# Cross-attention and gated low-rank layer: the first two steps in another order, with the first context turned by TensorE

## The chip, the cores and the metric

The kernel runs on one core of a Trainium2 chip. The metric is the device time of one execution in microseconds (us), smaller is better; with several runs it is their median. The core has five engines that work side by side: TensorE (PE, products and transposes, written to PSUM), VectorE (DVE), ScalarE (ACT), GpSimd (POOL) and SyncE (SP, which here only issues DMAs). PSUM holds eight banks of 128 partitions x 512 floats; this kernel uses them as four pairs, 0 to 3.

## The reference, cut to what matters

```
x, context: 32 batches of 128 x 1024 floats
xattn(layernorm(x), context):
    q = Wq x;  k, v = split(Wkv context)            # 8 heads of 64, Wq 512x128, Wkv 1024x128
    q = softmax(q, over the 64 of a head) * 64**-0.5
    k = softmax(k, over the 1024 positions)
    out = Wout ((k v^T)^T q) + b_out                # then a normalisation over the 128 rows, times g
x = x + xattn(...)
x = x + ffn(layernorm(x))                           # 64 experts of rank 16, top 16 per row
```

The second half (ffn) is not touched by the change.

## The kernel before

**Two stages.** The attention of the 32 batches comes first, to about 1050 us of the trace, the experts' part after it. Both write out by hand, for each engine apart, the order of its instructions, and every dependence is a semaphore: an engine works through its own list and stands still at the first instruction whose wait isn't met. Fp32 products are made of three fp32r products (`split_products`, L52 to L54: high times high, high times low, low times high), so that every operand needs a high part (a rounding copy, `..._hi`, mostly on ACT) and a low part (a subtraction, `..._lo`, on POOL or DVE).

**The attention is a software pipeline.** A step s makes, for batch s, the queries (`queries`, four jobs Q0 to Q3 of six products each) and the keys (`keys`, K0 to K3, six products each). For batch s-1 it turns the exponentiated keys (`turn_keys`, KT0 to KT3, eight transposes each), multiplies them with the turned context (`add_weighted`, four times six products into pair 3, the accumulator `acc`), folds in the weights (`fold`, job M0), turns the queries (QT0 to QT3), and adds up the output (`add_output`). Normalising x of batch s+1 and splitting the context of batch s+1 run in the same step. `z_hi`, `z_lo` are value weights times output weights, folded once (`centre_projection`, then `fold_weights`).

**The jobs share PSUM pairs 0 to 2 in a ring.** `RING` is the order in which PE does the jobs, `PAIR` the pair of each, and `FIRST_PAIR` the pairs of step 0, which has no jobs of an earlier batch. `wait_slot` goes back through the ring to the last job on the same pair and waits until that one has been read: for a K job until ACT has taken its exponential (`exp_keys`, L691), for a Q job until DVE has subtracted the maximum (`shift_queries`, L1035), for a KT job until ACT has copied it (`keys_copy`, L668).

**What each engine does for a job.** Q: DVE takes the maximum (`max_queries`, L1029) and subtracts it, ACT exponentiates (`exp_queries`, L686), DVE sums (L1041) and inverts (L1046), POOL multiplies (`norm_queries`, L548). K: DVE takes the minimum (`min_keys`, L1050), ACT exponentiates. KT: ACT copies (L668) and rounds (`keys_hi`, L673), POOL subtracts (`keys_lo`, L552), and PE's `add_weighted` waits for that.

**The start.** Step -1 loads x and the context of batch 0, and normalises x in two halves (`first_x`). Step 0 turns the query and key weights on PE (`turn_weights`, L1450), splits them on DVE (`weights`), and makes Q0, Q1, K0, K1, the projection, Q2, K2, Q3, K3. The context of batch 0 is also loaded in 32 x 32 blocks by 16 DMAs (`load_blocks`, L408) and turned by DVE (`turn_context`, L1091) into `cT`. The statistics of x of batch 1 are made by DVE (`stats_x`, `mean_x`). Step 1 begins with `fold_weights`; `z_hi` is taken by ACT and `z_lo` (L1378) by DVE, both from PSUM. Steps 0 to 3 are written out, steps 4 to 29 run in a loop.

Of the kernel before, what the change touches and what calls it, by code (L numbers as in the profile page):

```python
# [73 lines left out]
FIRST_PAIR = dict(Q0=2, K0=0, Q1=1, K1=2, Q2=0, K2=1, Q3=2, K3=0)  # L74
# [19 lines left out]
def xattn_ffn(nc, x, context, Wq, Wkv, Wout, b_out, g, A, B, Wr, out):  # L94
# [4 lines left out]
    with ExitStack() as ctx:  # L99
# [101 lines left out]
        z_folded, z_hi_ready, z_lo_ready = sem("z_folded"), sem("z_hi_ready"), sem("z_lo_ready")  # L201
# [32 lines left out]
        def pair(job, b=None):  # L234

            return FIRST_PAIR[job] if isinstance(b, int) and b == 0 and job in FIRST_PAIR else PAIR[job]

# [15 lines left out]
        def wait_slot(eng, job, s, edge):  # L253

            n, back = RING.index(job), 0
            while True:
                n -= 1
                if n < 0:
                    n, back = n + len(RING), back + 1
                if pair(RING[n], s - back if edge else None) != pair(job, s if edge else None):  # L260
                    continue
                kind, i = RING[n][:-1], int(RING[n][-1])
                if edge and s - back < 0:
                    return
                if edge and s - back == BATCHES and RING[n] in PLACES:
                    eng.wait_ge(w_lo_ready, PLACES.index(RING[n]) + 1)
                    return
# [128 lines left out]
        def _(sp):  # L396
# [70 lines left out]
            def step(s, par, edge):  # L467
# [16 lines left out]
                if not edge or 0 <= s + 1 < BATCHES:  # L484
                    load_blocks(s + 1, 1 - par)
# [25 lines left out]
            load_x(0, 0)  # L511
# [8 lines left out]
        def _(pool):  # L520
# [12 lines left out]
            def context_turned_lo(b):  # L533
# [3 lines left out]
                                   ALU.subtract).then_inc(cT_lo_ready, 1)  # L537

# [67 lines left out]
            def step(s, par, edge):  # L606
# [5 lines left out]
                elif edge and s == 0:  # L612
                    rstd_x(1)
                    x_lo(1, 1)
                    for i in range(2):
                        norm_queries(0, 0, i)
                    context_lo(1, 1)
                    context_turned_lo(0)
                    norm_queries(0, 0, 2)
# [44 lines left out]
        def _(act):  # L664
            def keys_copy(b, i):
                act.wait_ge(kT_turned, 4 * b + i + 1)
                wait_for(act, kT_lo_ready, 4 * b + i - 1)
                act.copy(kT[:, i % 2, :, :], slot(f"KT{i}")).then_inc(kT_copied, 1)  # L668
# [225 lines left out]

            def first_x():
# [9 lines left out]
            def first_step():  # L905

                exp_queries(0, 0, 0)
                negate_mean(1)
                shift_x(1)
                norm_x(1, 1)  # L910
                x_hi(1, 1)
                exp_queries(0, 0, 1)
                exp_keys(0, 0, 0)
                exp_keys(0, 0, 1)
                exp_queries(0, 0, 2)
                context_hi(1, 1)
                projection()
                exp_keys(0, 0, 2)
                context_turned_hi(0)
                exp_queries(0, 0, 3)  # L920
                exp_keys(0, 0, 3)

            def step(s, par, edge):
# [3 lines left out]
                if edge and s == FIRST_STEP:  # L927
# [3 lines left out]
                    context_hi(0, 0)  # L931
                    return
# [4 lines left out]
                if edge and s == 1:  # L937
                    act.wait_ge(z_folded, 1)
                    act.activation(z_hi[:, :], z_sum, ACT.Copy, bias=0.0, scale=DH ** -0.5).then_inc(z_hi_ready, 1)
# [59 lines left out]
        def _(dve):  # L999
# [52 lines left out]
            def stats_x(b, p, h):  # L1052

                if h == 0:
# [33 lines left out]
            def turn_context(b, p):  # L1088
                dve.wait_ge(blk_loaded[p], 16 * 8 * (b - p) + 256)
# [244 lines left out]
            def first_step():  # L1334

                weights()
                stats_x(1, 1, 0)
                max_queries(0, 0)
                shift_queries(0, 0, 0)
                stats_x(1, 1, 1)  # L1340
                mean_x(1)
                max_queries(0, 1)
                shift_queries(0, 0, 1)
                min_keys(0, 0, 0)
                sum_queries(0, 0, 0)
                invert_sums(0, 0)
                min_keys(0, 0, 1)
                sum_queries(0, 0, 1)
                invert_sums(0, 1)
                max_queries(0, 2)  # L1350
                shift_queries(0, 0, 2)
                turn_context(0, 0)
                min_keys(0, 0, 2)
                max_queries(0, 3)
                shift_queries(0, 0, 3)
                sum_queries(0, 0, 2)
                invert_sums(0, 2)
                min_keys(0, 0, 3)

            def step(s, par, edge):  # L1360
# [15 lines left out]
                if edge and s == 1:  # L1376
# [441 lines left out]
```

## Time and profile before

| | us |
|---|---|
| median of 3 runs | 1809.6 (1809.05 to 1810.23) |
| the profiled execution, time | 1808.81 |
| the profiled execution, span (first to last instruction) | 1807.0 |
| PE busy | 1771.6 (98%) |
| DVE busy | 1481.3 (82%) |
| ACT busy | 1077.6 (60%) |
| POOL busy | 1186.5 (66%) |

The page divides the span into 40 slices of 45 us. PE is busy nine tenths of nearly each, and of its first slice seven tenths. All that the change touches lies in that slice. The span begins at 0 with the first instruction; the execution's own time is 1.8 us longer than its span.

### The profile page before, as it was taken

How to read it: one execution, taken by the hardware profiler on the slowest of the kernel's cores; microseconds unless marked ns; L12 is line 12 of the kernel's file. 1: busy time of each engine (PE TensorE's matmuls, PEld its weight loads, DVE VectorE, ACT ScalarE, POOL GpSimd, SP SyncE). 2: the span in 40 equal slices, each digit the busy share in tenths (PEclk: the TensorE clock that was granted, in tenths of full speed). 3: DMA queues.
4: the chain of work that ended last, by engine and by line, in shares of the span. 5: the costliest groups of instructions: out<-in, count | busy, mean ns of one | idle time of the engine just before them, and what ended most of it. 6: DMA issues, size and time to landing. Idle time of an engine off the chain costs nothing.

```text
span 1807.0 us, 29294 instructions
## 1 busy us (share of the span) xinstructions
PE 1771.6 (98%) x9586; PEld 1530.4 (85%) x9586; DVE 1481.3 (82%) x2076; ACT 1077.6 (60%) x1368; POOL 1186.5 (66%) x549
## 2 busy tenths in 40 slices
PE   7999999999999999999999889999999999999998
PEld 5888888888888888888888788999999999999987
DVE  8999999999999999999999886777777777777751
ACT  6898988889898888989889742222222222222210
POOL 5787887878787787878778727555555555555531
PEclk9999999999999999999999999999999999999999
DMA  5232323233232323223233454444444444444441
GB/s 134 62 76 69 80 65 83 61 67 77 63 78 66 82 62 74 73 60 77 67 70 99 139 177 154 164 157 155 157 159 153 162 163 163 158 159 159 156 135 47
DMA packets 289869, 197.00 MB, mean 109 GB/s; under 512 B 214496, under 2 KB 255968, under 8 KB 289824
## 3 DMA queue, kind: packets, MB, share of 16 engines
q1 hardware_dynamic: 280784, 189.60, 36.2%
q10 hardware_dynamic: 9040, 6.82, 1.3%
q8 instruction: 26, 0.43, 0.1%
q14 instruction: 19, 0.16, 0.0%
HBM read 130.29 MB, written 70.25 MB: 111 GB/s over the span
## 4 chain that ended last, share of the span: by engine, by line
PE 82%; DVE 7%; issue 5%; POOL 3%; ACT 3%; ACTq 0%; DMA 0%; DVEq 0%; POOLq 0%
PE ps L52 25%; PE ps L54 23%; PE ps L53 23%; PE ps L1515 6%; PE ps L1505 5%; DVE k_min L1050 2%; DVE t_lo L1077 1%; POOL rstd_c L563 1%; ACT t_hi L723 1%; ACT ek L691 1%; POOL o_blk L569 1%; POOL hT_lo L578 1%; DVE w_ra_lo L1095 0%; POOL xT_lo L573 0%; DVE x L1208 0%
## 5 line engine op out<-in xcount | busy, mean ns | idle before, releaser
L548 POOL TENSOR_TENSOR eq<-eq,q_inv 128x1024 f32<-128x1024 f32 x128 | 243.1, 1910 | 159.8 <-DVE q_inv L1046 159.8
L552 POOL TENSOR_TENSOR kT_lo<-kT,kT_hi 128x1024 fp32r<-128x1024 f32 x128 | 306.1, 2404 | 22.0 <-ACT kT_hi L673 22.0
L573 POOL TENSOR_TENSOR xT_lo<-work,xT_hi 128x1024 fp32r<-128x1024 f32 x31 | 74.1, 2391 | 289.8 <-ACT xT_hi L783 289.8
L52 PE MATMUL ps<-w_ra_hi,xT_hi 128*128 128x384 f32 (+1 forms) x768 | 250.8, 327 | 2.7 <-DVE xT_lo L1151 1.5
L54 PE MATMUL ps<-w_ra_hi,xT_lo 128*128 128x384 f32 (+1 forms) x768 | 250.2, 326 | 0.0
L53 PE MATMUL ps<-w_ra_lo,xT_hi 128*128 128x384 f32 (+1 forms) x768 | 250.2, 326 | 0.0
L52 PE MATMUL ps<-w_b_hi,hT_hi 128*128 128x512 f32 x496 | 196.0, 395 | 0.0
L54 PE MATMUL ps<-w_b_hi,hT_lo 128*128 128x512 f32 x496 | 194.1, 391 | 0.0
L53 PE MATMUL ps<-w_b_lo,hT_hi 128*128 128x512 f32 x496 | 193.6, 390 | 0.0
L563 POOL TENSOR_TENSOR rstd_c<-var_c,minus_half 128x32 f32<-128x32 f32 x32 | 173.5, 5421 | 10.0 <-DVE var_c L1121 10.0
L1021 DVE SCALAR_TENSOR_TENSOR ql<-ps,k_inv,qh 128x1024 fp32r<-128x1024 f32 x128 | 160.9, 1257 | 18.0 <-ACT qh L680 18.0
L1050 DVE TENSOR_REDUCE k_min<-ps 128x1 f32<-128x1024 f32 x128 | 155.9, 1218 | 12.6 <-PE ps L54 12.6
L691 ACT ACTIVATE ek<-ps,k_min 128x1024 f32<-128x1024 f32 x128 | 141.9, 1108 | 33.3 <-DVE k_min L1050 33.3
L1029 DVE TENSOR_REDUCE q_max<-ps 128x16 f32<-128x1024 f32 x128 | 155.2, 1212 | 5.7 <-PE ps L54 4.7
L680 ACT ACTIVATE qh<-ps,k_inv 128x1024 fp32r<-128x1024 f32 x128 | 142.8, 1116 | 26.3 <-PE ps L1505 24.2
L1035 DVE TENSOR_TENSOR eq<-ps,q_max 128x1024 f32<-128x1024 f32 x128 | 155.5, 1215 | 3.3
L1041 DVE TENSOR_REDUCE q_sum<-eq 128x16 f32<-128x1024 f32 x128 | 153.3, 1198 | 0.0
L772 ACT ACTIVATE ps<-o_blk 128x1024 f32<-128x1024 f32 x28 | 28.8, 1029 | 207.1 <-DVE o_blk L1111 207.1
L668 ACT COPY kT<-ps 128x1024 f32<-128x1024 f32 x128 | 129.6, 1012 | 34.4 <-PE ps L1515 34.4
L52 PEld LDWEIGHTS ps<-w_ra_hi,xT_hi 128*128 128x128 f32 x768 | 144.2, 188 | 4.9 <-POOL xT_lo L573 2.0
L53 PEld LDWEIGHTS ps<-w_ra_lo,xT_hi 128*128 128x128 f32 x768 | 144.2, 188 | 1.1
L54 PEld LDWEIGHTS ps<-w_ra_hi,xT_lo 128*128 128x128 f32 x768 | 144.2, 188 | 0.0
(162 smaller groups left out, 4748.5 us busy)
## 6 DMA issues: line engine op xcount, KB each, us to landing
x_sb<-in_x SPq DMA_DIRECT2D x64, 512.0 KB, 4.5
ctx_sb<-in_ctx SPq DMA_DIRECT2D x32, 512.0 KB, 3.6
ctx_blk<-in_ctx SPq DMA_DIRECT2D x512, 32.0 KB, 2.3
attention_out<-o_sb SPq DMA_DIRECT2D x32, 512.0 KB, 2.7
o_sb<-attention_out SPq DMA_DIRECT2D x32, 512.0 KB, 4.6
x_turn<-x_blk SPq DMA_DIRECT2D x31, 512.0 KB, 2.6
work<-x_turn SPq DMA_DIRECT2D x124, 128.0 KB, 2.8
h_turn<-h_blk SPq DMA_DIRECT2D x31, 512.0 KB, 3.4
```

Of the source, the lines that this page charges most:

```text
L52: pe.matmul(out, stat_hi, mov_hi, start=first, stop=False)
L53: pe.matmul(out, stat_hi, mov_lo, start=False, stop=False)
L54: return pe.matmul(out, stat_lo, mov_hi, start=False, stop=last)
L548: pool.tensor_tensor(v, v, per_row(q_inv[:, i, :], 2 * HEADS, DH), ALU.mult).then_inc(q_normed, 1)
L552: pool.tensor_tensor(kT_lo[:, i % 2, :, :], kT[:, i % 2, :, :], kT_hi[:, i % 2, :, :].bitcast(F32), ALU.subtract).then_inc(kT_lo_ready, 1)
L563: pool.tensor_tensor(rstd_c[:, :], var_c[:, :], w["minus_half"][:, 0:1].broadcast_to([P, NBLK]), ALU.pow).then_inc(rstd_c_ready, 1)
L691: act.activation(ek[p][:, i, :], flat(f"K{i}", b), ACT.Exp, bias=k_min[:, p, i:i + 1], scale=-1.0, accum_out=k_sum[:, p, i:i + 1]).then_in ...
L1021: dve.scalar_tensor_tensor(out=q_lo[:, j % 2, :], in0=flat(f"QT{j}"), scalar=k_inv[:, p, j:j + 1], in1=q_hi[:, j % 2, :].bitcast(F32), op0 ...
L1029: dve.tensor_reduce(q_max[:, i, :], src, X, ALU.max).then_inc(q_max_ready, 1)
L1035: dve.tensor_tensor(dst, src, per_row(q_max[:, i, :], 2 * HEADS, DH), ALU.subtract).then_inc(q_shifted, 1)
L1041: dve.tensor_reduce(q_sum[:, i, :], v, X, ALU.add).then_inc(q_summed, 1)
L1050: dve.tensor_reduce(k_min[:, p, i:i + 1], flat(f"K{i}", b), X, ALU.min).then_inc(k_min_ready, 1)
```

## The change

It rewrites steps -1, 0 and the beginning of 1; steps from 2 on and the experts' part are the same instructions.

- **x of batch 0 in two DMAs** of half a row each, and the first of DVE's two statistics waits only for the first.
- **Identity products on PE** (`keep_busy`): eight 128 x 128 fp32 products of `ident` with itself before the weights' transposes, two behind them; nothing reads them.
- **The first context is turned by PE**: `turn_first_context` does eight transposes into pair 3 between Q0 and Q1, and ACT copies them to `cT`. The 16 block DMAs of batch 0 and DVE's `turn_context(0, 0)` are gone.
- **The statistics of x of batch 1 go to ACT** (`second_stats`): two passes with an accumulated sum (the mean, then the squares of x minus mean) and two small instructions, ahead of `exp_queries(0, 0, 0)`.
- **Key products ahead of the last two queries**: PE does Q0, context, Q1, K0, K1, K2, projection, K3, Q2, Q3 (`FIRST_RING`, with pairs of its own), and the other engines follow that order.
- **The folded weights end step 0**: PE's `fold_weights` comes behind Q3; ACT copies the result to SBUF (`z_all`, in `o_sb`) and rounds it; POOL makes `z_lo` from there instead of DVE. `add_weighted` waits for the copy, `fold` for `z_lo`.
- **Step 1 opens with KT0 and KT1** instead of Q0, with pairs of its own (`SECOND_PAIR`).

```diff
+FIRST_RING = ["Q0", "Q1", "K0", "K1", "K2", "K3", "Q2", "Q3"]
+FIRST_PAIR = dict(Q0=2, Q1=1, K0=0, K1=2, K2=1, K3=0, Q2=2, Q3=1)
+SECOND_RING = ["KT0", "KT1", "Q0"] + [job for job in RING if job not in ("Q0", "KT0", "KT1")]
+SECOND_PAIR = dict(Q0=1, KT1=2, KT2=2, Q1=1, KT3=2)
...
-            load_x(0, 0)
+            sp.dma_start(x_sb[:, 0, 0:BANK], x[0][:, 0:BANK]).then_inc(half_loaded, 16)
+            sp.dma_start(x_sb[:, 0, BANK:N], x[0][:, BANK:N]).then_inc(x_loaded[0], 16)
...
+            def keep_busy(count):
+                for _ in range(count):
+                    pe.matmul(warm, ident[:, :], ident[:, :], start=True, stop=True)
+
             def turn_weights():
                 pe.wait_ge(ident_ready, 1)
+                keep_busy(8)
...
+                keep_busy(2)
                 pe.wait_ge(qk_lo_ready, 1)
...
+            def turn_first_context():
+
+                pe.wait_ge(ctx_loaded[0], 16)
+                for m in range(NCH):
+                    last = pe.transpose(acc_flat[:, m * P:(m + 1) * P], ctx_sb[0][:, m * P:(m + 1) * P], ident[:, :])
+                last.then_inc(first_turned, 1)
...
+            def folded_weights():
+
+                act.wait_ge(z_folded, 1)
+                act.activation(z_all, z_sum, ACT.Copy, bias=0.0, scale=DH ** -0.5).then_inc(z_copied, 1)
+                act.wait_ge(z_copied, 1)
+                act.copy(z_hi[:, :], z_all).then_inc(z_hi_ready, 1)
+
+            def second_stats():
+
+                act.wait_ge(x_loaded[1], 16)
+                act.activation(scratch[0], x_sb[:, 1, :], ACT.Identity, bias=0.0, scale=1.0,
+                               accum_out=x_sum[:, :]).then_inc(x_mean_ready, 1)
+                act.wait_ge(x_mean_ready, 2)
+                act.activation(neg_mean[:, :], x_sum[:, :], ACT.Copy, bias=0.0, scale=-1.0 / N).then_inc(neg_mean_ready, 1)
+                act.wait_ge(neg_mean_ready, 2)
+                act.activation(scratch[1], x_sb[:, 1, :], ACT.Square, bias=neg_mean[:, 0:1], scale=1.0,
+                               accum_out=x_squares[:, :]).then_inc(x_squared, 1)
...
+            def folded_weights_lo():
+                pool.wait_ge(z_hi_ready, 1)
+                pool.tensor_tensor(z_lo[:, :], z_all, z_hi[:, :].bitcast(F32), ALU.subtract).then_inc(z_lo_ready, 1)
```

How it stands on ACT, from the first context's rounding (`ctx_hi`) to the end of step 0 before. `eq` are the queries of a job, `ek` with `k_sum` the keys, `xn` the normalised x of batch 1.

```order
L709 CAST ctx_hi_69<-ctx_sb_67 128x1024 [waits ctx_loaded0]
L686 ACTIVATE eq_81<-eq_81 128x1024 [waits q_shifted]
L735 ACTIVATE neg_mean<-mv 128x1 [waits x_mean_ready]
L740 ACTIVATE shift<-rstd,neg_mean 128x1 [waits neg_mean_ready,rstd_ready]
L745 ACTIVATE xn<-x_sb,shift,rstd 128x1024 [waits xn_lo_ready,shift_ready]
L751 CAST xn_hi_74<-xn 128x1024 [waits xn_ready]
L686 ACTIVATE eq_81<-eq_81 128x1024 [waits q_shifted]
L691 ACTIVATE ek_83,k_sum<-ps,k_min 128x1024 [waits k_min_ready] x2
L686 ACTIVATE eq_81<-eq_81 128x1024 [waits q_shifted]
```

The same stretch of ACT in the changed kernel:

```order
L730 CAST ctx_hi_69<-ctx_sb_67 128x1024 [waits ctx_loaded0]
L926 ACTIVATE kT,x_sum<-x_sb 128x1024 [waits x_loaded1]
L929 ACTIVATE neg_mean<-x_sum 128x1 [waits x_mean_ready]
L931 ACTIVATE kT,x_squares<-x_sb,neg_mean 128x1024 [waits neg_mean_ready]
L934 ACTIVATE veps<-x_squares 128x1 [waits x_squared]
L707 ACTIVATE eq_81<-eq_81 128x1024 [waits q_shifted]
L950 COPY cT<-ps 128x1024 [waits first_turned]
L761 ACTIVATE shift<-rstd,neg_mean 128x1 [waits neg_mean_ready,rstd_ready]
L707 ACTIVATE eq_81<-eq_81 128x1024 [waits q_shifted]
L777 CAST cT_hi<-cT 128x1024 [waits c_turned]
L712 ACTIVATE ek_83,k_sum<-ps,k_min 128x1024 [waits k_min_ready] x2
```

The four statistics instructions and the copy of the turned context stand ahead, and the normalisation of x behind two keys.

On POOL, from the inverse deviation of batch 1 to step 1's first keys, before (`eq` is `norm_queries`):

```order
L525 TENSOR_TENSOR rstd<-veps,minus_half 128x1 [waits xn_ready,veps_ready]
L542 TENSOR_TENSOR xn_lo_76<-xn,xn_hi_74 128x1024 [waits xn_hi_ready]
L548 TENSOR_TENSOR eq_81<-eq_81,q_inv 128x1024 [waits q_inv_ready] x2
L530 TENSOR_TENSOR ctx_lo_72<-ctx_sb_68,ctx_hi_70 128x1024 [waits ctx_hi_ready,ctx_loaded1]
L535 TENSOR_TENSOR cT_lo<-cT,cT_hi 128x1024 [waits cT_hi_ready]
L548 TENSOR_TENSOR eq_81<-eq_81,q_inv 128x1024 [waits q_inv_ready]
L552 TENSOR_TENSOR kT_lo<-kT,kT_hi 128x1024 [waits kT_hi_ready] x2
```

The same stretch of POOL in the changed kernel:

```order
L541 TENSOR_TENSOR rstd<-veps,minus_half 128x1 [waits xn_ready,veps_ready]
L551 TENSOR_TENSOR cT_lo<-cT,cT_hi 128x1024 [waits cT_hi_ready]
L568 TENSOR_TENSOR eq_81<-eq_81,q_inv 128x1024 [waits q_inv_ready]
L562 TENSOR_TENSOR xn_lo_76<-xn,xn_hi_74 128x1024 [waits xn_hi_ready]
L568 TENSOR_TENSOR eq_81<-eq_81,q_inv 128x1024 [waits q_inv_ready] x2
L546 TENSOR_TENSOR ctx_lo_72<-ctx_sb_68,ctx_hi_70 128x1024 [waits ctx_hi_ready,ctx_loaded1]
L557 TENSOR_TENSOR z_lo<-o_sb,z_hi 128x1024 [waits z_hi_ready]
L572 TENSOR_TENSOR kT_lo<-kT,kT_hi 128x1024 [waits kT_hi_ready] x2
```

`cT_lo` has gone to the front, and `z_lo` stands directly ahead of the first two `kT_lo`.

## Rows read from the trace of the kernel before

**Rows 1.** Two stretches: length, busy PE, PEld, DVE, ACT, POOL, clock, DMA share, GB/s.

```profile
29.70:61.16 31.46, 28.96 (x155) 23.28 (x156) 28.52 (x36) 26.61 (x36) 21.50 (x12) 1.00 0.44 95
61.16:92.62 31.46, 31.32 (x174) 25.97 (x173) 29.26 (x37) 27.96 (x37) 24.62 (x13) 1.00 0.29 66
```

**Rows 2.** PE in order of time, K2 of steps 1 and 2: start, duration.

```profile
51.53 0.39 PE L52 MATMUL ps<-ctx_hi,wk_hi 128*128 128x512 f32 x1
...
83.04 0.39 PE L52 MATMUL ps<-ctx_hi,wk_hi 128*128 128x512 f32 x1
```

**Rows 3.** The chain that ended last, in order of time: start, duration, what.

```profile
0.75 3.44 DMA x_sb<-in_x
...
33.31 1.21 ACT ek L691 x2
...
35.77 1.02 ACT kT L668
...
37.94 4.76 POOL kT_lo L552 x2
42.74 0.50 PE ps L52
```

**Rows 4.** DVE in order of time, 4 to 46 us.

```profile
4.21 1.29 DVE L1058 BATCH_NORM_STATS2 stats<-x_sb 128x6 f32<-128x512 f32 x2 [1.71 <-DMA x_sb<-in_x]
...
10.42 0.68 DVE L1003 TENSOR_TENSOR xn_lo<-xn,xn_hi 128x512 fp32r<-128x512 f32 x1
...
12.26 1.22 DVE L1029 TENSOR_REDUCE q_max<-ps 128x16 f32<-128x1024 f32 x1 [0.56 <-PE ps L54]
13.52 1.22 DVE L1035 TENSOR_TENSOR eq<-ps,q_max 128x1024 f32<-128x1024 f32 x1
...
26.05 1.24 DVE L1091 STREAM_TRANSPOSE cT<-ctx_blk 128x1024 f32<-128x1024 f32 x1
...
35.58 1.21 DVE L1378 SCALAR_TENSOR_TENSOR z_lo<-ps,z_hi 128x1024 fp32r<-128x1024 f32 x1
...
44.88 1.18 DVE L1035 TENSOR_TENSOR eq<-ps,q_max 128x1024 f32<-128x1024 f32 x1
```

**Rows 5.** PE in order of time, 9 to 36 us.

```profile
9.32 0.77 PE L52 MATMUL ps<-wq_hi,xn_hi 128*128 128x512 f32 x1 [2.17 <-DVE xn_lo L1003]
...
14.58 0.63 PE L52 MATMUL ps<-ctx_hi,wk_hi 128*128 128x512 f32 x1
...
15.75 0.40 PE L53 MATMUL ps<-ctx_lo,wk_hi 128*128 128x512 f32 x1
15.99 0.39 PE L54 MATMUL ps<-ctx_hi,wk_lo 128*128 128x512 f32 x1
...
21.25 0.50 PE L52 MATMUL ps<-wq_hi,xn_hi 128*128 128x512 f32 x1 [2.50 <-ACT ek L691]
```

**Rows 6.** One stretch, columns as in the first group; the clock is seventh.

```profile
21.20:25.20 4.00, 3.95 (x11) 3.07 (x12) 3.53 (x5) 1.21 (x2) 4.00 (x3) 0.59 0.56 116
```

**Rows 7.** ACT in order of time, 9 to 30 us.

```profile
9.72 1.04 ACT L709 CAST ctx_hi<-ctx_sb 128x1024 fp32r<-128x1024 f32 x1
...
16.83 1.24 ACT L745 ACTIVATE xn<-x_sb,shift,rstd 128x1024 f32<-128x1024 f32 x1
...
19.06 1.05 ACT L686 ACTIVATE eq<-eq 128x1024 f32<-128x1024 f32 x1
20.01 1.09 ACT L691 ACTIVATE ek<-ps,k_min 128x1024 f32<-128x1024 f32 x1
21.01 0.19 ACT L691 ACTIVATION_READ_ACCUMULATOR ek<-ps,k_min 128x1 f32 x1
...
28.07 1.18 ACT L717 COPY ek<-ps 64x512 f32<-64x512 f32 x2
```

**Rows 8.** POOL in order of time, 31 to 36 us.

```profile
31.55 2.38 POOL L535 TENSOR_TENSOR cT_lo<-cT,cT_hi 128x1024 fp32r<-128x1024 f32 x1 [0.89 <-ACT cT_hi L756]
33.88 1.90 POOL L548 TENSOR_TENSOR eq<-eq,q_inv 128x1024 f32<-128x1024 f32 x1
```

More of the change, by code:

```diff
@@ L232, in xattn_ffn, with pair, ring @@
                      "QT": q_lo_ready}
-        def pair(job, b=None):
-            return FIRST_PAIR[job] if isinstance(b, int) and b == 0 and job in FIRST_PAIR else PAIR[job]
+        def pair(job, s=None):
+            special = {0: FIRST_PAIR, 1: SECOND_PAIR}.get(s, {}) if isinstance(s, int) else {}
+            return special.get(job, PAIR[job])
+        def ring(s):
+            return {0: FIRST_RING, 1: SECOND_RING}.get(s, RING) if isinstance(s, int) else RING
         def slot(job, b=None):
@@ L253, in wait_slot @@
         def wait_slot(eng, job, s, edge):
-            n, back = RING.index(job), 0
+            order, back = ring(s if edge else None), 0
+            n = order.index(job)
             while True:
@@ L258, in wait_slot @@
                 if n < 0:
-                    n, back = n + len(RING), back + 1
-                if pair(RING[n], s - back if edge else None) != pair(job, s if edge else None):
+                    back += 1
+                    order = ring(s - back if edge else None)
+                    n += len(order)
+                if pair(order[n], s - back if edge else None) != pair(job, s if edge else None):
                     continue
-                kind, i = RING[n][:-1], int(RING[n][-1])
+                kind, i = order[n][:-1], int(order[n][-1])
                 if edge and s - back < 0:
                     return
-                if edge and s - back == BATCHES and RING[n] in PLACES:
-                    eng.wait_ge(w_lo_ready, PLACES.index(RING[n]) + 1)
+                if edge and s - back == BATCHES and order[n] in PLACES:
+                    eng.wait_ge(w_lo_ready, PLACES.index(order[n]) + 1)
                     return
@@ L613, in step @@
                     rstd_x(1)
+                    context_turned_lo(0)
+                    norm_queries(0, 0, 0)
                     x_lo(1, 1)
-                    for i in range(2):
-                        norm_queries(0, 0, i)
+                    norm_queries(0, 0, 1)
+                    norm_queries(0, 0, 2)
                     context_lo(1, 1)
-                    context_turned_lo(0)
-                    norm_queries(0, 0, 2)
+                    folded_weights_lo()
                 else:
@@ L1052, in stats_x @@
             def stats_x(b, p, h):
-                if h == 0:
+                if isinstance(b, int) and b == 0:
+                    dve.wait_ge(*((half_loaded, 16) if h == 0 else (x_loaded[0], 16)))
+                elif h == 0:
                     dve.wait_ge(x_loaded[p], 8 * (b - p) + 16)
@@ L1375, in step @@
                     shift_queries(s, par, 0)
-                if edge and s == 1:
-                    dve.wait_ge(z_hi_ready, 1)
-                    dve.scalar_tensor_tensor(out=z_lo[:, :], in0=z_sum, scalar=DH ** -0.5, in1=z_hi[:, :].bitcast(F32),
-                                             op0=ALU.mult, op1=ALU.subtract).then_inc(z_lo_ready, 1)
                 if X_:
@@ L1550, in fold @@
                 wait_slot(pe, "M0", s, edge)
+                if edge and s == 1:
+                    pe.wait_ge(z_lo_ready, 1)
                 for j in range(CH):
@@ L1730, in first_step @@
                 keys(0, 0, 1, True)
+                keys(0, 0, 2, True)
                 centre_projection()
+                keys(0, 0, 3, True)
                 queries(0, 0, 2, True)
-                keys(0, 0, 2, True)
                 queries(0, 0, 3, True)
-                keys(0, 0, 3, True)
+                fold_weights()
             def step(s, par, edge):
@@ L1745, in step @@
                 if edge and s == 1:
-                    fold_weights()
+                    turn_keys(s, par, 0, edge)
+                    turn_keys(s, par, 1, edge)
                 if Q:
                     queries(s, par, 0, edge)
-                if KT:
+                if KT and not (edge and s == 1):
                     turn_keys(s, par, 0, edge)
```

60 lines of the change are left out of this document (32 added, 28 removed).

## The prediction

> **What bounds the kernel now.** First the busy table and the 40 slices: PE is busy 98% of the span, and less in the first slice than in nearly all others. Then two stretches of one step's length [rows 1]: from 61.16 on PE is busy 31.32 of 31.46 us, so PE sets the pace of a full step, and from 29.70, inside step 1, 28.96 of 31.46. The same product of steps 1 and 2 starts at 51.53 and 83.04 [rows 2], 31.51 apart: by 51.5 the pipeline runs at its final pace. Whatever the change gains or loses before that is carried to the end unaltered; nothing behind it is edited. Last the chain of waits [rows 3]: the last key exponential of batch 0 (33.31), KT0, its copy (35.77), its rounding, then two `kT_lo` on POOL, 4.76 us from 37.94. PE's second `add_weighted` starts on them at 42.74, and from there PE hardly pauses. So the question is: when does that product start after the change?
>
> **How I work it out.** I walk the new orders engine by engine with durations of before. An instruction over 128 x 1024 holds DVE for 1.15 to 1.25 us [rows 4]; ACT for 1.0 (copies, rounding, queries), 1.1 (keys with their accumulator) or 1.25 (normalising x) [rows 7]; POOL for 2.35 (`_lo`) or 1.9 (queries) [rows 8]. A job of six products takes PE 2.56 us at 0.43 apart (1.2 GHz) and 1.4 at 0.23 apart (2.4 GHz) [rows 5].
>
> **The start, to DVE's first maximum.** x of batch 0 is there at 4.2 [rows 3], then two statistics take 1.29 [rows 4]. With x in halves only one is left behind the second half: 0.6 us off everything up to Q0, which starts at 8.7 instead of 9.32 [rows 5]. If the second half lands late the gain here is 0, if all else of the halves helps 0.7. Q0's six products ran 0.43 apart, because PE had done little before; the spacing fell to 0.23 only between 14.58 and 15.75, after 5.3 us of unbroken work [rows 5]. The eight identity products stand between the identity and the weights' arrival, at no cost, since PE had nothing to do there. I take it that the level is then high for Q0: 1.2 us more. Q0 would be ready at 10.4; DVE comes free from `xn_lo` at 11.1 less 0.6, so its first maximum starts at 10.5 instead of 12.26 [rows 4]: **1.8 us earlier**.
>
> **What leaves DVE:** the statistics of batch 1 (1.29 and two small ones, 1.65), the context's turn (1.24) and `z_lo` (1.21) [rows 4]: 4.1 us. With 1.8 that is 5.9 us, the most that could arrive if DVE were alone. It isn't.
>
> **What comes to ACT.** `ctx_hi` ends at 10.2 (9.72 [rows 7], less 0.6). The two accumulating passes have no row; the nearest are a key exponential with accumulator, 1.09 and 0.19, and the normalisation, 1.24 [rows 7]. So 1.2 to 1.45 each; with the two small ones 2.8 to 3.5, and I take 3.3: ACT is free at 13.5. `exp_queries(0,0,0)` could have started at 12.9, so the statistics cost 0.5 of the path, and ACT from then on doesn't pause: query 14.5, copy of the turned context 15.5, shift 15.8, query 16.8, `cT_hi` 17.8, two keys 20.0, normalisation 21.2, key 22.3, `xn_hi` 23.3. K3 waits for the first key (18.9), Q2 behind it for the second: Q2 is ready at 21.8. DVE: maximum 21.9 to 23.15, shift to 24.4, a sum, the sum of Q2, inverse of Q1 at 26.9, Q3's maximum 26.8, shift to 29.45.
>
> **POOL then sets the end.** Its queue from the inverse of Q1 (26.9) on: two `norm_queries` (1.9 each), `ctx_lo` (2.35), `z_lo` (2.35, taken from DVE), two `kT_lo` (4.76): 13.3 us without a pause, to 40.1. Each input is there by then: `ctx_hi` 27.6, `z_hi` 32.5 (query 30.4, copy, rounding), `kT_hi` 34.5. Queued behind `z_lo` are the two `kT_lo`, and PE waits for those: the move of `z_lo` to POOL costs the path 2.35, where on DVE it would have been covered. PE: `fold_weights` 26.7 to 28.5, KT0, KT1, Q0 of step 1 to 31.7, K0 33.5 (KT0 copied), KT2 35.4, Q1, first `add_weighted` 37.8 to 39.2, second at 40.1 instead of 42.74. **Gain 2.6 us.** DVE is not later than that: it waits 2.4 us for Q0 of step 1 and starts Q1's subtraction near 41.8, against 44.88 [rows 4]; it is through at 43.0 and K1's products only at 43.9, so it has 0.9 to spare.
>
> **Removed DMAs, ring, semaphores.** The 16 block DMAs of batch 0 are off SP; the next context and x loads move forward, all ahead of need. The block loads of batch 1 are released by the ACT copy at 15.5 and take some 12 us to issue, used near 41: covered by 14 us. The pairs of step 1 make KT2 wait for KT1's copy and Q2 for Q1's shift (43.0), about when PE gets there. The eight context transposes cost PE 0.9 between Q0 and Q1; PE then waits for `ctx_lo` (13.0) anyway: nothing.
>
> **The clock once more.** PE now idles from Q3 (24.1) to 26.7, waiting for `b_copied`. Before, the same length of idling (2.50 ahead of 21.25 [rows 5]) was followed by a granted clock of 0.59 over 4.0 us [rows 6]: 3.3 us at half speed, 1.65 us lost. Here it would fall on the fold, KT0, KT1 and Q0 of step 1; against DVE's 0.9 of slack up to 0.7 gets through. Bounds 0 and 0.7, I take 0.3, near the middle, since whether the level falls is a matter of timing. Sum: 2.6 - 0.3 = **2.3 us**. The profiled execution took 1808.81, 0.8 under the median 1809.6 and under the fastest timed run, so it was no slow one; 1808.81 - 2.3 = 1806.5, and for the median 1807.3.
>
> The level's rise is the disputed term. The Trainium skill (TensorE: Matmul & The Clock Gate, What's actually happening) says that the default is the low level, that activity releases it, and that the monitor is free-running: "it doesn't reset when your kernel starts". By that rule the identity products may raise the clock anywhere between their end and Q0, and a fall at the gap comes in some runs and not in others. The rows show one rise and one fall and can't tell this; where the rule lets the rise come after Q0, the sum is that of the first rival.
>
> **Rivals.**
> *The clock comes late.* The identity products end before the weights are there, the transposes behind them are short, and Q0 still runs 0.43 apart. Then Q0 ends at 11.3, the eight transposes at 13.1, Q1 near 14.4: DVE's second maximum comes at 14.5 instead of 12.9, 1.6 late, and the gain is 1.0, with the fall 0.3. Time 1808.6 to 1809.3. For it: before, nothing less than 5.3 us of unbroken work raised the level. Against: here PE is busy from the identity on with only short pauses.
> *More arrives.* DVE's 5.9 are held back by ACT, then POOL. If the accumulating passes take 1.2 and the sum of Q2 comes 1 us earlier, POOL's queue starts near 25.8, and the gain is 3.7 to 4: 1805.6 to 1805.9. Against: PE, too, must then reach `add_weighted` by 39.
> *Slower: PE starves twice.* With DVE and ACT ahead PE is thinly loaded from 24 to 40, and behind a late rise (1.6) and a fall at the fold (0.7) a second fall at K0 or KT2 would cost 1.65 on the path, for then PE reaches the second `add_weighted` later than POOL. 2.6 - 1.6 - 0.7 - 1.65 = -1.35, 1810.9. It decides once the losses pass 2.6. Against: before, the granted clock stayed at 1.00 from 29.70 on with 2.5 us of idling in that step [rows 1].
>
> **Chances.** Forecast (gain 1.3 to 3.6) 0.63, late clock 0.19, more 0.12, slower 0.06. A measurement of this kernel can tell about 0.2%, 3.6 us, from no change; so faster by more than that is 0.12, slower by more 0.03 (half of the last rival, with a cause unseen), and within 0.85. The range: 1805.5 takes in most of the case of more, 1809.7 the late clock with the fall.
>
> **What the profile after would show.** Right: Q0's products 0.23 apart and DVE's first maximum near 10.5; ACT without a pause from 10 to 25; POOL unbroken from 27 to 40 with `z_lo` ahead of `kT_lo`; the second `add_weighted` near 40.3; K2 of step 1 near 49.1 and of step 2 31.5 later. Wrong: Q0 0.43 apart (first rival); ACT pausing for x of batch 1 ahead of its statistics, each us of which moves the end by one; a PE wait on something other than `kT_lo` at the second `add_weighted`, which would make POOL's sum the wrong bound; or a steady step other than 31.46, which nothing in the change should cause.

## The result, with the profile after

| | before | after |
|---|---|---|
| median, 20 runs of each, us | 1809.28 (1808.3 to 1810.52) | 1806.03 (1804.79 to 1809.07) |
| profiled execution, time (span) | 1808.81 (1807.0) | 1806.05 (1804.3) |

The ratio is 0.9982 (95% interval 0.9977 to 0.9988): 3.25 us less, 0.18%. The forecast was a gain of 2.3 us, 1807.3, within 1805.5 to 1809.7. The number holds; the way to it holds only in part, and that is what the rest is about.

The start first. PE in order of time in the changed kernel, the rows that answer to [rows 5] and [rows 3] (start, duration, engine, line, operation, then idle time before and what ended it):

```profile
9.02 0.47 PE L52 MATMUL ps<-wq_hi,xn_hi 128*128 128x512 f32 x1 [1.12 <-DVE xn_lo L1044]
9.32 0.39 PE L53 MATMUL ps<-wq_lo,xn_hi 128*128 128x512 f32 x1
9.56 0.40 PE L54 MATMUL ps<-wq_hi,xn_lo 128*128 128x512 f32 x1
...
26.80 3.01 PE L1517 MATMUL ps<-ek 128*128 128x256 f32 x8 [3.06 <-ACT bias L739]
29.61 2.59 PE L1564 MATMUL ps<-ident,ek 128*128 128x128 f32 x16
31.95 0.48 PE L52 MATMUL ps<-wq_hi,xn_hi 128*128 128x512 f32 x1
...
40.11 0.49 PE L52 MATMUL ps<-kT_hi,cT_hi 128*128 128x512 f32 x1 [0.67 <-POOL kT_lo L572]
...
44.78 0.50 PE L52 MATMUL ps<-wq_hi,xn_hi 128*128 128x512 f32 x1 [0.75 <-DVE eq L1076]
```

Q0's products now start 0.23 to 0.24 apart behind the first, which takes 0.30. The second `add_weighted` starts at 40.11, on `kT_lo`, where the forecast had put it (40.1). But the fold takes 3.0 us, Q0 of step 1 starts at 31.95, and there is a new wait: at 44.78 PE waits for DVE's subtraction of Q1.

POOL in the same stretch; the rows answer to [rows 8]:

```profile
26.89 3.77 POOL L568 TENSOR_TENSOR eq<-eq,q_inv 128x1024 f32<-128x1024 f32 x2 [0.74 <-DVE q_inv L1087]
30.61 2.39 POOL L546 TENSOR_TENSOR ctx_lo<-ctx_sb,ctx_hi 128x1024 fp32r<-128x1024 f32 x1
32.95 2.41 POOL L557 TENSOR_TENSOR z_lo<-o_sb,z_hi 128x1024 fp32r<-128x1024 f32 x1
35.29 4.76 POOL L572 TENSOR_TENSOR kT_lo<-kT,kT_hi 128x1024 fp32r<-128x1024 f32 x2
```

Behind the first wait of 0.74 these are thirteen us without a pause, as summed. DVE in the changed kernel; the rows answer to [rows 4]:

```profile
10.72 1.22 DVE L1070 TENSOR_REDUCE q_max<-ps 128x16 f32<-128x1024 f32 x1
...
33.63 1.22 DVE L1070 TENSOR_REDUCE q_max<-ps 128x16 f32<-128x1024 f32 x1 [4.48 <-PE ps L54]
...
43.54 1.19 DVE L1076 TENSOR_TENSOR eq<-ps,q_max 128x1024 f32<-128x1024 f32 x1
```

DVE waits 4.5 us for Q0 of step 1, not 2.4, and from 33.63 to 44.7 it hardly stops. ACT's accumulating passes, which had no row before:

```profile
10.61 1.06 ACT L926 ACTIVATE kT<-x_sb 128x1024 f32<-128x1024 f32 x1 [0.18 <-DMA x_sb<-in_x]
11.58 0.19 ACT L926 ACTIVATION_READ_ACCUMULATOR kT<-x_sb 128x1 f32 x1
...
12.03 1.15 ACT L931 ACTIVATE kT<-x_sb,neg_mean 128x1024 f32<-128x1024 f32 x1
...
13.41 1.04 ACT L707 ACTIVATE eq<-eq 128x1024 f32<-128x1024 f32 x1
```

And stretches of the changed kernel, with the columns of [rows 1]: the pause ahead of the fold, the fold with KT0 and KT1, what follows; then two steps.

```profile
25.20:28.60 3.40, 1.80 (x6) 1.57 (x7) 3.40 (x6) 2.35 (x5) 2.66 (x2) 0.85 0.46 76
28.60:31.20 2.60, 2.60 (x12) 2.21 (x12) 0.55 (x1) 1.99 (x3) 2.60 (x3) 0.54 0.95 323
31.20:34.00 2.80, 2.80 (x19) 2.44 (x17) 0.37 (x1) 2.77 (x3) 2.80 (x2) 1.00 0.62 89
...
26.90:58.36 31.46, 29.67 (x150) 23.67 (x151) 24.88 (x33) 24.38 (x32) 24.09 (x12) 0.95 0.33 75
58.36:89.82 31.46, 31.31 (x173) 25.95 (x173) 29.26 (x37) 27.99 (x37) 24.67 (x12) 1.00 0.30 71
```

Behind 3 us of idling the granted clock falls: it is 0.85 over the end of the pause and the first half of the fold, 0.54, nearly all at the lower level, over the rest of the fold, KT0 and the first of KT1, and 1.00 again from 31.2 on.

**Where the 2.7 us of span went.** Four stretches, cut at the same instructions in every kernel: up to ACT's first `t_hi` (the rounded result of `add_weighted` for batch 0, which the output product reads), from there to the last `t_hi` (the rest of the attention, mostly its loop), to DVE's first output sum (`out_sb`, the first of the experts' rows), and to the last but one (the tail). Each number is a difference of starts in the traces.

| | first t_hi | loops | to first output | to last but one |
|---|---|---|---|---|
| before | 51.73 | 978.57 | 68.10 | 692.91 |
| after | 50.07 | 979.60 | 67.71 | 691.19 |
| difference | -1.66 | +1.03 | -0.39 | -1.72 |

The start gives 1.7, the loops give 1.0 of it back, 0.4 come on the way to the first output, and 1.7 come from the tail, in which the change edits nothing. In the tail the rows keep the same pace in both kernels until about 1720 us; the whole 1.7 is lost in the next two rows of the kernel before. For each row SP stores x to a buffer in DRAM (`x_turn`) and fetches it back turned (`work`). SP before, in one of those rows (start, time to issue, what); the time from the store's issue to the next line is that of the store, since the next fetch waits for it:

```profile
1732.45 0.32 SPq L430 DMA_DIRECT2D x_turn<-x_blk  x1
1736.83 1.74 SPq L425 DMA_DIRECT2D work<-x_turn  x4
```

The same store after:

```profile
1730.54 0.32 SPq L445 DMA_DIRECT2D x_turn<-x_blk  x1
1733.17 1.75 SPq L440 DMA_DIRECT2D work<-x_turn  x4
```

4.38 us and 2.63. Before, PE then stood still; the second line is from a second trace of the same kernel:

```profile
1744.59 0.42 PE L52 MATMUL ps<-w_ra_hi,xT_hi 128*128 128x320 f32 x1 [0.97 <-POOL xT_lo L573]
...
1745.56 0.42 PE L52 MATMUL ps<-w_ra_hi,xT_hi 128*128 128x320 f32 x1 [1.20 <-POOL xT_lo L573]
```

And the DMA view of the kernel before, 1734 to 1736, shows a packet that no line of the kernel issues (queue, kind: packets, MB, share):

```profile
q8 instruction: 1, 0.02, 3.0%
```

After, the packets of that queue lie elsewhere, the nearest at 1727.5 and 1751.9.

### The profile page after: what moved, and what is told of

The parts are those of the page before. It is cut to its first block, busy times and chain, and to the rows that moved or that the text cites. A ratio compares the mean times of both kernels' runs of the same rounds, so it can differ in the third digit from the quotient of the medians.

```text
span 1804.3 us, 29347 instructions
## 1 busy us (share of the span) xinstructions
PE 1773.6 (98%) x9614; PEld 1531.5 (85%) x9614; DVE 1476.2 (82%) x2070; ACT 1082.9 (60%) x1375; POOL 1189.7 (66%) x550
## 4 chain that ended last, share of the span: by engine, by line
PE 85%; DVE 7%; issue 3%; ACT 3%; POOL 2%; ACTq 0%; DMA 0%; DVEq 0%; SPq 0%; POOLq 0%
PE ps L52 25%; PE ps L54 24%; PE ps L53 24%; PE ps L1564 6%; PE ps L1554 4%; DVE k_min L1091 2%; DVE t_lo L1120 1%; ACT t_hi L744 1%; POOL rstd_c L583 1%; ACT ek L712 1%; DVE w_ra_lo L1138 0%; DVE q_max L1070 0%; DVE eq L1076 0%; PE ps L1639 0%; DVE o_blk L1154 0%
```

## The experiments

Theory A of the start: the identity products bring the level of Q0 forward (1.2), POOL's queue sets the second `add_weighted`, and Q0 of step 1, late behind the fold, KT0 and KT1 at the low level, turns DVE into the second bound. Theory A of the tail: packets that carry PE's instructions fall on the `x_turn` store or not, depending on how many instructions stand ahead. The rival for both is that the executions differ by themselves. The table collects every trace by the four stretches; edits and expectations follow.

| | median, us | first t_hi | loops | to first output | to last but one |
|---|---|---|---|---|---|
| before again | (1809.79) | 52.15 | 978.83 | 67.94 | 693.37 |
| after again | 1806.91 | 50.66 | 979.01 | 67.70 | 691.22 |
| no identity products | 1808.59 | 51.40 | 978.88 | 68.08 | 691.22 |
| Q0 first | 1805.12 | 48.88 | 979.20 | 67.71 | 691.19 |
| before, 55 more on PE | 1808.44 | 53.21 | 978.76 | 69.35 | 691.22 |
| before, start only | 1807.30 | 52.50 | 979.34 | 68.33 | 691.30 |
| Q0 first, z_lo late | 1806.20 | 49.91 | 979.30 | 71.58 | 691.17 |
| same, pause filled | 1808.25 | 49.61 | 978.91 | 67.68 | 691.24 |
| Q0 first, z_lo on DVE | 1804.50 | 50.69 | 978.85 | 67.92 | 691.35 |
| Q0 first, pause filled | 1807.35 | 50.73 | 979.66 | 67.71 | 691.22 |
| Q0 first, 55 more on PE | (1813.30) | 53.72 | 979.58 | 71.29 | 691.22 |
| Q0 first, 221 more on PE | (1827.23) | 71.69 | 979.05 | 67.73 | 691.24 |

(In brackets: one execution.) The kernel before had medians of 1808.67 to 1809.28 beside them. The stretches are those of one execution of each kernel, and that is seldom the median one: it took 3.2 us more than the median for `z_lo` late and 3.3 less for the same with the pause filled. So the stretches tell where a trace spent its time; how much of a median each explains is not shown. Of the stretches the tail is steady: 691.17 to 691.35 in the twelve traces other than the two of before, whether the execution was a short or a long one.

**Both kernels again.** No edit.

> The kernel before, unchanged, for a second profile. Theory A (the two profiles differ by more than the start, because the last rows of the experts' part lost 1.7 us in the profile of before to one late transfer): the 0.97 us pause of TensorE near 1744 and the late outputs are gone here, span 1805.3 to 1806. Rival B (that pause belongs to the kernel before): it is there again, span near 1807. In both the first t_hi stands at 51.7.

> The changed kernel, unchanged, for a second profile and more times. Both theories: the first t_hi at 50.1 give or take 0.7 (by where the slow stretch falls), ratio 0.998. Theory A (the step of the loop is the same, the 1 us lost between steps 3 and 31 is chance): the lead at the last t_hi is between 0.6 and 1.7. Rival B (the loop is slower after the change): again near 0.6, with steps of 31.50.

Before: the store took 3.80, the tail 693.37. After: 2.6 and 691.22; ratio 0.9987 (0.9978 to 0.9996). So the tail's part repeats, against the theory A of the first of these runs, which took the pause for chance. The start does less well: in this trace of after, the level rose within Q0, so that DVE's first maximum came at 11.35 instead of 10.72, and the first `t_hi` 0.6 later.

**No identity products.**

```diff
-                keep_busy(8)
...
-                keep_busy(2)
```

> The changed kernel without the ten identity products. Theory A (they raise the clock for Q0): Q0's products stand 0.43 apart, DVE's second maximum comes 1 to 1.6 us later than 13.1, the first t_hi 1 to 1.6 later, and the median is 1807.0 to 1807.7. Rival B (the level would be high by Q0 anyway, or the loss is absorbed by DVE's and ACT's queues): within 0.3 us of the changed kernel.

Q0's first product takes 0.77 and DVE's first maximum comes at 11.97, 1.25 late; the first `t_hi` at 51.40, 1.33 later than in the first trace of after and 0.74 than in the second. The median is 1.7 over that of after beside it, more than the 1.0 to 1.6 expected; ratio to before 1.0 (0.9991 to 1.0009). The identity products are worth their 1.2, when they work. Open is why this median is within 0.4 of the kernel before, although its tail takes 691.22 too; its trace is the shortest of its eleven executions.

**Q0 first in step 1.** Step 1 opens as before, with Q0; all else as changed.

```diff
-SECOND_RING = ["KT0", "KT1", "Q0"] + [job for job in RING if job not in ("Q0", "KT0", "KT1")]
+SECOND_RING = RING
...
-                if edge and s == 1:
-                    turn_keys(s, par, 0, edge)
-                    turn_keys(s, par, 1, edge)
                 if Q:
                     queries(s, par, 0, edge)
-                if KT and not (edge and s == 1):
+                if KT:
```

> The changed kernel with step 1 opening with Q0 as before (the pairs of step 1 stay). Theory A (after the change DVE's queue from Q0 of step 1 on sets the end, since DVE stood 4.5 us waiting for Q0 behind fold, KT0 and KT1): DVE's maximum of step 1 starts about 31.4 instead of 33.6, PE's wait of 0.75 for DVE ahead of Q2 goes, and the first t_hi comes 0.6 to 0.9 earlier, then bounded by kT_lo at 40.1: ratio 0.9978. Rival B (POOL's queue sets the end, as the forecast had it, and KT0 must be early): no change, or up to 0.9 later, because ACT waits for KT0.

The first `t_hi` comes at 48.88, 1.2 earlier than after; 1805.12, ratio 0.9979 (0.9970 to 0.9988). The chain of waits of this kernel, in order of time, is the one that the prediction had summed for the change itself:

```profile
26.73 1.21 POOL eq L568
27.94 0.65 issue
28.59 1.90 POOL eq L568
30.49 2.35 POOL ctx_lo L546
32.84 2.35 POOL z_lo L557
35.19 4.70 POOL kT_lo L572 x2
39.89 0.04 issue
39.94 0.50 PE ps L52
```

With the fold as slow (26.64, 2.93 us) but Q0 right behind it, DVE's maximum starts at 31.67 and Q1's subtraction at 41.63; PE no longer waits for it. The first `t_hi` was expected 0.6 to 0.9 earlier and came 1.2 earlier; 0.2 of this is there already at DVE's first maximum (10.56 for 10.72). So the step's new opening, and not the move of `z_lo`, costs the changed kernel its last us.

**Before, with 55 more instructions on PE.** Waits that are met, ahead of the weights' transposes. The 110 waits of the edit are 55 instructions in the trace, two waits in each.

```diff
                 pe.wait_ge(ident_ready, 1)
+                for _ in range(110):
+                    pe.wait_ge(consts_set, 1)
```

> The kernel before with nothing changed but 55 more semaphore instructions in TensorE's stream, in its idle time ahead of the weights' transposes. Theory A (the 1.7 to 2.2 us that both profiles of before lose in the last rows come from TensorE's instruction fetch, which there falls on the store of x_turn; any shift of TensorE's stream by some 56 instructions moves it off): the first t_hi stays at 51.7 to 52.2, the x_turn store near 1732 lands in 2.6 instead of 3.8 to 4.4, outputs 0 to 30 take 691.2 instead of 692.9, and the median is 1.2 to 2 us under the kernel before. Rival B (the loss belongs to the time at which the rows run, or is chance): outputs still take 692.9, ratio 1.000.

The tail fell to 691.22 and the store to 2.62, with nothing changed in the work. The start lost 1.5 (the transposes begin at 6.95 instead of 5.22), the way to the first output 1.2, so that the median is 1808.44, ratio 0.9999 (0.9990 to 1.0008), where 1.2 to 2 less had been expected. In the traces the tail's gain is that of a shifted instruction stream, and belongs to no step of the change; that it arrives in the median isn't shown, since the padding costs 1.5 at the start.

**Before, with the start only.** The two halves of x and the ten identity products.

> The kernel before with two parts of the change: x of batch 0 in halves, and the ten identity products. Theory A (DVE's order in step 0 with its 4.1 us more of work sets the pace, so a start 1.5 us earlier arrives nearly whole): DVE's first maximum at 10.7, the first t_hi at 50.3 to 50.9. Rival B (later waits take it back): t_hi at 51.5. In both the last rows should run without the loss if the fetch theory holds (some 40 instructions more), median 1806 to 1807.3.

1807.30, ratio 0.9993 (0.9984 to 1.0002). In its trace Q0 runs at the high level (its first product takes 0.47) but the statistics of batch 1, which stand ahead of the maximum on DVE, wait for their load:

```profile
11.89 0.69 DVE L1063 BATCH_NORM_STATS2 stats<-x_sb 128x6 f32<-128x512 f32 x1 [1.03 <-DMA x_sb<-in_x]
12.51 1.21 DVE L1032 TENSOR_REDUCE q_max<-ps 128x16 f32<-128x1024 f32 x1
```

The maximum starts at 12.51, later than before (12.26), and the first `t_hi` at 52.50, where 50.3 to 50.9, or by the rival 51.5, had been expected. Half a us more goes at Q2, ahead of which PE idles 3.68 us instead of 2.50; the granted clock is low over all six of its products:

```profile
21.48 0.80 PE L52 MATMUL ps<-wq_hi,xn_hi 128*128 128x512 f32 x1 [3.68 <-ACT ek L694]
```

A faster Q0 alone brings nothing in that execution. That taking the statistics off DVE is what lets it through fits this, but no run moves them alone. In this trace the store of the next row took 4.55 us, with a packet 0.7 us behind its issue, and the tail still took 691.30.

**z_lo behind the four kT_lo on POOL** (Q0 first), and the same **with PE's pause filled** by twelve identity products ahead of the fold.

```diff
                     context_lo(1, 1)
-                    folded_weights_lo()
...
                         keys_lo(s - 1, 3)
+                    if edge and s == 1:
+                        folded_weights_lo()
```

The second has this as well:

```diff
                 queries(0, 0, 3, True)
+                pe.wait_ge(k_exp, 4)
+                for _ in range(12):
+                    pe.matmul(ps[:, 0, 0, 0:P], ident[:, :], ident[:, :], start=True, stop=True)
                 fold_weights()
```

> The changed kernel with Q0 opening step 1, and z_lo on POOL behind the four kT_lo instead of ahead of them. Theory A (with Q0 first POOL's queue sets the end, and z_lo in it costs what kT_hi allows): kT_lo starts at 34.6 instead of 35.1, bounded by kT_hi, the second add_weighted 0.4 to 0.6 earlier, first t_hi 48.3 to 48.5. Rival B (DVE or the fold's wait for z_lo becomes the bound): no change against 48.88 or later.

> As r7, and twelve identity products in TensorE's pause between Q3 and the fold, behind the last key exponential. Theory A (the pause lets the clock fall to 1.2 GHz, and that delays fold, Q0, KT0, KT1): the granted clock is 1.00 throughout 22 to 32, the fold takes 1.9 instead of 3.0, KT0 is ready 1 us earlier, kT_hi and with it kT_lo up to 0.8 earlier, first t_hi 47.6 to 48.2. Rival B (ACT's queue, not TensorE, sets kT_hi): same t_hi as r7 within 0.2.

`kT_lo` starts only 0.3 earlier (34.86), and a new wait closes the way on ACT, in the kernel without the filling:

```profile
46.76 2.41 POOL L557 TENSOR_TENSOR z_lo<-o_sb,z_hi 128x1024 fp32r<-128x1024 f32 x1
49.12 0.56 POOL L541 TENSOR_TENSOR rstd<-veps,minus_half 128x1 f32<-128x1 f32 x1
...
49.71 0.29 ACT L762 ACTIVATE shift<-rstd,neg_mean 128x1 f32<-128x1 f32 x1 [1.62 <-POOL rstd L541]
49.91 0.57 ACT L745 CAST t_hi<-ps 128x512 fp32r<-128x512 f32 x1
```

`rstd` is queued behind `z_lo`, `shift` waits for it, and `t_hi` stands behind `shift`: 49.91 instead of 48.88. With the pause filled the clock stays at 1.00 and the fold takes 1.89 instead of 3.22, though it starts 0.4 later (27.14), behind the filling; yet the first `t_hi` comes at 49.61: the same wait. The first edit measured 1806.20 (0.9984, 0.9975 to 0.9993), the second 1808.25 (0.9994, 0.9985 to 1.0003).

**z_lo on DVE, and the pause filled with z_lo left on POOL** (both with Q0 first). The edit of the first; that of the second is the filling shown above.

```diff
-                    folded_weights_lo()
...
                     max_queries(s, 0)
                     shift_queries(s, par, 0)
+                if edge and s == 1:
+                    dve.wait_ge(z_hi_ready, 1)
+                    dve.tensor_tensor(z_lo[:, :], z_all, z_hi[:, :].bitcast(F32), ALU.subtract).then_inc(z_lo_ready, 1)
```

> The kernel with Q0 first in step 1, and z_lo made by DVE (behind the subtraction of Q0 of step 1) instead of by POOL. My prediction said that z_lo on DVE would have been covered. Theory A (DVE has no room there: in the kernel with Q0 first it is busy from 31.7 to 42.8 without a pause): POOL's first two kT_lo start 0.5 earlier, since kT_hi is the next bound, but Q1's subtraction ends 1.2 later, at 44.0, and PE waits for it ahead of Q2; the first t_hi comes at 49.2 to 49.9 instead of 48.9. Theory B (covered on DVE, as the prediction said): first t_hi at 48.0 to 48.7, and the time 0.2 to 0.9 less.

> The kernel with Q0 first in step 1, z_lo on POOL ahead of kT_lo, plus twelve identity products in PE's pause between Q3 and the fold, which keep the granted clock at 1.00 there. Theory A: with Q0 first POOL's queue sets the second add_weighted, so the fold, KT0 and Q0 are 1 to 2 us earlier, z_hi too, but ctx_lo occupies POOL until 32.8 and the first t_hi moves by 0.3 at most (48.6 to 49.1); the clock's fall costs nothing on this path. Theory B: the fall costs on the path, and the first t_hi moves to 48.0 or before.

Neither is settled. With `z_lo` on DVE the trace gives 50.69: the fold took 3.75 at the low level, so that `kT_lo` waited for `kT_hi` until 36.15. But the ten times fall into two groups, six of 1803.7 to 1804.6, five of them under the best time of the kernel with Q0 first (1804.47), and four of 1806.0 to 1810.6. The median, 1804.50, is the lowest of all, but on another chip than Q0 first, on which before is 0.3 lower too; the ratio 0.9984 (0.9975 to 0.9994) overlaps that of Q0 first. So `z_lo` on DVE may be covered, as the prediction said, when the clock is kind; the trace at hand is not of that kind. With the pause filled, the trace was unlucky at the other end:

```profile
9.23 0.76 PE L52 MATMUL ps<-wq_hi,xn_hi 128*128 128x512 f32 x1 [1.87 <-DVE xn_lo L1044]
9.79 0.63 PE L53 MATMUL ps<-wq_lo,xn_hi 128*128 128x512 f32 x1
10.21 0.63 PE L54 MATMUL ps<-wq_hi,xn_lo 128*128 128x512 f32 x1
```

All six products of Q0 are at the low level in spite of the identity products, DVE's first maximum comes at 12.16 instead of 10.56, and the first `t_hi` at 50.73. That is the price of the prediction's first rival, 1.6, but not its way. The level didn't come late. The last of the identity products already stood 0.11 apart, and the stretches up to Q0 and from Q0 on (columns as in [rows 1]) show a fall, in the pause of 1.87 us that PE makes ahead of Q0:

```profile
5.00:9.20 4.20, 2.17 (x14) 1.50 (x14) 2.95 (x7) 2.74 (x6) 0.56 (x1) 1.00 0.87 303
9.20:12.60 3.40, 3.37 (x10) 2.71 (x11) 2.21 (x4) 3.02 (x6) 1.51 (x1) 0.50 0.92 235
```

With `z_lo` on DVE PE paused 1.78 us there, and Q0 ran at the high level. What the filling does to the path can't be read from it. Both kernels with the pause filled have medians 2 us over their twins without; why is open.

**Q0 first, with 55 and with 221 more instructions on PE.** The edit as above, with 110 and 442 waits. Both start later than expected, 4.8 and 22.8 us instead of some 3 and 20.

> The kernel with Q0 first in step 1 and 55 instructions more on PE's queue (waits that are met) ahead of the weights' transposes; it computes the same. The start is later by some 3 us. Theory A (the place of the instruction packets in the tail hangs on the number of PE's instructions ahead): the packet is not yet back on the x_turn store; the store takes 2.6 us and from the first output sum to the last but one it takes 691.2 us.

> The same with 221 instructions more, so that together with the change's own (some 35) PE's stream ahead of the tail is longer by 256 than in the kernel before. The start is later by some 20 us. Theory A (an instruction packet for each 256 of PE's instructions, and it is that packet that delays the store): the packet falls on the x_turn store in the last but two rows again, the store takes 3.8 to 4.4 us instead of 2.6, and from the first output sum to the last but one it takes 692.9 us, as in the kernel before. Theory B (the store's 4.4 us came from something else in the kernel before): the store takes 2.6 us, and the stretch 691.2.

With 55 the store takes 2.62 and the tail 691.22, as expected. With 221 the packet is back on the store (it begins at 1752.1), and the store is longer; but 3.46, not 3.8 to 4.4, and the tail stays at 691.24:

```profile
1751.66 0.32 SPq L445 DMA_DIRECT2D x_turn<-x_blk  x1
1755.12 1.74 SPq L440 DMA_DIRECT2D work<-x_turn  x4
```

Half of theory A holds: the packet delays the store. That this costs the tail 1.7 us was not reproduced by one delayed store of 0.8 us. The shift wasn't the one meant either. The pages count 28 products and 28 weight loads more in the changed kernel, and with the waits between them the trace has 55 instructions more on PE, not the expectation's 35; with 221 that makes 276, 20 past the 256 aimed at. The kernel without identity products has 16 more than before, and looks the same: there the store of this row takes 3.09, and the tail 691.22.

**All stores together.** From 1650 us on the fourteen traces have 71 `x_turn` stores. Sixteen have a packet of q8 that begins between 0.8 us ahead of the issue and 2.12 behind it; these took 2.73 to 4.55 us. The 55 others took 2.61 to 2.66, those too with a packet 1.1 to 1.6 ahead or 2.15 and 2.39 behind. These bounds were read off the same stores; but no store was long without a packet, and none was of the usual length with one inside them. Together with the shifts that settles the cause of the long stores. What they cost: in the two traces of before three stores in a row are hit (3.14, 3.39, 4.38 in one, 3.15, 3.41, 3.80 in the other), PE idles 0.97 and 1.20 us behind the third, and the tail takes 1.7 to 2.2 longer; in no other trace is more than one store hit by over 0.5, and there the tail stays within 0.2 of 691.2. So the rows behind have some slack. Whether it is the series that costs, or the third store alone because it is delayed by over 1.1 us in that row, these traces can't tell: the one longer store (4.55) fell a row later.

## Why the prediction was right, and where not

**Right, by rows of after.** The start to DVE's maximum: 10.72 for 10.5. ACT: the accumulating passes 1.25 and 1.34, free at 13.41 for 13.5, no pause of over 0.3 us up to 25.3. POOL: queue from 26.89 for 26.9, 13.2 us, second `add_weighted` at 40.11 for 40.1, on `kT_lo`. The identity products: 1.25 by the run without them, for 1.2.

**The step that was mis-sized: the clock at the pause.** I took 0.3 from bounds of 0 and 0.7. PE idled 3.06 instead of 2.6, and fold, KT0, KT1 and Q0 ran from 26.80 to DVE's maximum at 33.63, 6.8 us instead of 5.2. Of these 1.6 the 0.9 that DVE had to spare swallow a part; what is left is the wait of 0.75 at 44.78, a little over the upper bound; the term is 0.45 too small. The fall itself cost 1.6, as priced (1.65). The opening with two key turns ahead of Q0 is what puts DVE behind all of it: Q0 first gives 48.88 with the same slow fold. K2 of step 1 starts at 49.87 instead of 51.53, 1.7 earlier and not the 2.3 of the sum, in the second trace of after (first `t_hi` 50.66) 1.1.

**The step that failed: "whatever the change gains or loses before that is carried to the end unaltered".** Two things fall outside it. The loops give back 0.2 to 1.0, by which two traces are compared. 0.3 of it goes at the loop's entry, where from the `t_hi` of batch 2 to that of batch 3 it takes 31.9 us instead of 31.5 to 31.6, in every trace with the changed order but one (`z_lo` on DVE, 31.57). It is lost on POOL, whose `xn_lo` starts 0.14 us behind its input in the kernel before and 0.49 behind it after; POOL's `kT_lo` is that much later, and PE waits 0.3 for it. POOL before, then after:

```profile
123.43 2.41 POOL L542 TENSOR_TENSOR xn_lo<-xn,xn_hi 128x1024 fp32r<-128x1024 f32 x1 [1.02 <-ACT xn_hi L751]
...
122.12 2.41 POOL L562 TENSOR_TENSOR xn_lo<-xn,xn_hi 128x1024 fp32r<-128x1024 f32 x1 [1.38 <-ACT xn_hi L772]
```

All fourteen traces are alike in this: 0.49 in the nine in which POOL makes `z_lo`, 0.14 in the five in which it doesn't and has one instruction less ahead. So it goes with the move of `z_lo`; why one instruction there costs 0.35 is open, and so is the rest of what the loops give back, which varies from trace to trace. And the tail gives 1.7 to 2.2, from where the instruction packets fall. In these kernels the edits that added instructions on PE moved them in all that followed, edited or not. In the two profiled executions 1.66 of the start, 0.39 on the way to the first output and 1.72 of the tail, less 1.03 of the loops, make the 2.7. The forecast had 2.3 from the start alone; the start gave 1.66, and 0.6 of that was left at the end of the attention. Its number is right to 1.3 us, of which 0.3 lie in the median of before that it started from (1809.6 for 1809.28), by luck: a gain that it didn't know stood in for one that didn't arrive.

**The rivals.** Q0 ran late at the low level in two traces with identity products out of ten. In the second trace of after the level rose within Q0, as the rival had it, and DVE's first maximum was 0.6 late; with Q0 first and the pause filled the level had risen and fell again ahead of Q0, which costs 1.6 and which no rival named. So it was rightly a matter of chance within each execution, not of the kernel, and may be one reason why the 20 times of after spread over 4.3 us; but the times of before spread over 3.2 in two later sets, against 2.2 in the first. The rule that the prediction cited from the Trainium skill (TensorE: Matmul & The Clock Gate, What's actually happening) is that of a monitor that doesn't start with the kernel. The traces agree with it: with the same instructions up to there DVE's first maximum came at 10.56 in one kernel and at 12.16 in the other. More arrives: its condition, a POOL queue from 25.8, didn't come (26.7 to 26.9); the 2.85 of the trace with Q0 first are the forecast's own path, 0.2 earlier. Slower: no second starving of PE was seen.

**The better kernel** is the changed one with Q0 first in step 1: 1805.12 beside 1808.94 for before and 1806.91 for after on the same chip, eleven runs of each of the two.

## What to carry to other kernels

Ask of a pause that you leave on TensorE what stands behind it at the low clock and which engine waits for that; the job that feeds the busiest engine goes first. A gain of a few us in a long kernel should be cut into stretches at fixed instructions and looked at in each, since much of it may come from a place that the edit doesn't touch (here 1.7 of 2.7 us of the traces). To tell such a gain from that of an edit, shift the instruction stream alone, by instructions that do nothing.

## What the hardware showed that was not expected

- Packets of kind "instruction" on q8 (0.02 MB each) come some 24 us apart outside the loops and almost never inside: before, none from 170 to 948 us and none from 1248 to 1685. A 512 KB store of 2.63 us took up to 4.55 with one on it. That q8 carries PE's instructions is inferred: more instructions on PE move its packets, and in the tail they begin 230 to 274 of PE's instructions apart.
- Fifty-five waits that are met made PE's first transposes start at 6.95 instead of 5.22, and in the kernel with Q0 first 221 moved the first `t_hi` by 22.8 us: some 0.1 us each. In that kernel 55 moved it by 4.8.
- The same kernel, on the same inputs, has Q0 at the high or the low level: DVE's first maximum at 10.72 and 11.35 in two traces of after, at 10.56 and 12.16 in two kernels that are alike up to there. A pause of 1.87 us on PE was followed by the low level in one trace, one of 1.78 by the high level in another.
- From the last `t_hi` to the first output sum it takes 67.7 to 68.3 us in eleven traces, and 69.35, 71.29 and 71.58 in three others. The cause wasn't found.
